# Four graph networks in one kernel: first loads in another sequence, score products of two lanes in one call, one bank for a late product

## The chip, the cores and the metric

The kernel runs on all 8 NeuronCores of one Trainium2 chip. Each core takes 8 of the 64 graphs. A time is the device time of the slowest core in microseconds (us); the metric is the median of several runs. Engines: PE is TensorE, ACT is ScalarE, DVE is VectorE, POOL is GpSimd, SP is SyncE, which issues transfers.

## The reference

A graph has 128 nodes with 256 features (x, 128 x 256) and a weighted adjacency matrix (adj, 128 x 128). Four layers follow one another, each as `x = layernorm(x + layer(x, adj))`:

```python
# L0: attention by neighbours, three diffusion steps
Xw = X @ Wv + bv;  sj = Xw @ aw[:d, 0];  si = Xw @ aw[d:, 0]
e = leaky_relu(sj[:, None, :] + si[:, :, None] + ab[0], 0.2)
alpha = A * exp(e);  T = alpha / (alpha.sum(-1, keepdims=True) + 1e-12)
for k in range(3):
    H = H + Xk @ Wk[k] + bk[k];  Xk = T @ Xk
out = relu(H)
# L1: 8 heads of 32, masked scores
Xp = X @ Wp[h] + bp;  Xc = Xp @ C[h].T
attn = tanh(A * (Xc @ Xp.T));  out = relu(concat(attn @ Xp))
# L2: one softmax weight per node
q, k = split(x @ W_qk.T);  w = softmax(sum((q @ k.T) / 8 * adj, -1), nodes);  out = w * (x @ W_v.T)
# L3: three graph convolutions
x = relu(adj @ (x @ W1) + b1);  x = relu(adj @ (x @ W2) + b2);  out = adj @ (x @ W3) + b3
```

## The kernel before

A core's 8 graphs are four lanes (l0 to l3) of two graphs (G = 2). Each engine has one program, written out by hand as a list of steps over lanes, and each step waits on semaphores that count the lanes that have passed a point. The engines meet only there. Nothing is scheduled at run time: an engine whose next step has to wait stops, with all that stands behind it.

PSUM has eight banks, two per lane. Lanes 0 and 1 are early: in layer L0 their side work (a_y2, a_si, a_rsum, a_rt) stands in `side`, the banks of lane 2 or 3. A product in near full precision is split: ACT copies an operand to a rounded high part, DVE subtracts it to get the low part, and PE adds three matmuls (`product`).

Steps of PE that are spoken of below: `start` and `start_bias` (the products of wv_cols with the attention vector), `a_y2` (X times the second weight, W_Y2, with two columns that carry the attention terms), `a_xw1` and `a_xw0` (X times W_Z and W_H, one call is half a lane, six matmuls), `a_si`, `a_rsum`, `a_rt` (turning and summing attention rows), `a_ty2` and `a_tz` (diffusion), `a_x1t` (a lane's rows turned for layer L1), `a_xpt`, `a_xp`, `a_xct` (heads), `a_scores`, `a_xht`, `a_xh` (attention), `b_` and `c_` steps (layers L2 and L3; `c_ax` is adj times the rows that enter L3, `c_wt` turns a lane's softmax weights). On DVE `a_scores` masks the products with adj in the same rows, `norm_stats`, `norm_aggr`, `norm_eps` and `norm_rows` normalize, `c_wsum` is the dot product of layer L2. `warm` is a set of matmuls of ones, whose result nothing reads. In the profile L350 to L352 are the three matmuls of `product`, L633 is `warm`, L640 `start`, L648 `start_bias`, L429 `a_si`, L436 `a_rsum`, L451 `a_ty2`, L465 the bias product, L473 `a_tz`, L491 `a_xct`, L499 `a_xp`, L515 `a_scores` of PE, L525 `a_xht`, L380 `c_ax` and `c_h2`, L562 `c_wt`; L860 and L855 are ACT's copies from PSUM and of weights, L880 its `a_y2`; on DVE L1195 is the masking, L1091 statistics, L1100 aggregates, L1098 the spacer, L1114 `norm_rows`, L1205 and L1208 `c_wsum`.

Of the kernel before, what the change touches and what calls it, by code (L numbers as in the profile page):

```python
# [23 lines left out]
P = 128  # L24
# [48 lines left out]
class Lane:  # L73
# [3 lines left out]
    def __init__(self, n, ps, sb):  # L77
# [81 lines left out]
def build(nc, x, xT, aT, wraw, wvT, bk, cT, out):  # L159
    with ExitStack() as ctx:  # L160
# [32 lines left out]
        chunk_loaded = [[sem(f"w{n}_chunk{c}_loaded") for c in range(C)] for n in range(2)]  # L193
        w_loaded = [None, None] + [sem(f"w{n}_loaded") for n in range(2, 8)]
# [16 lines left out]
        xt0_loaded = [sem(f"xt_loaded0_chunk{c}") for c in range(C)]  # L211
        xt_loaded = [None] + [sem(f"xt_loaded{n}") for n in range(1, LANES)]
# [43 lines left out]
        qak_ready = sem("qak_ready")  # L256
# [36 lines left out]
        def _(sp):  # L293
# [32 lines left out]
            load_adj(l1)  # L326
            load_x(l0)
            load_xt(l3)
# [18 lines left out]
        def _(pe):  # L347
# [51 lines left out]
            def side_is_free(t):  # L399

                if not t.early:
                    pe.wait_ge(trans_ready, t.n - LANES // 2 + 1)

# [5 lines left out]
            def a_y2(t, b):  # L409
                has_xa(t)  # L410
                side_is_free(t)
                rows_times(t.side[:, b, 0:Y2W], t.xa_hi, t.xa_lo, b, W_Y2, Y2W, True, True).then_inc(y2_mm, 1)

            def a_xw1(t, b, chunks=range(C)):
                has_xa(t, chunks)
                if t.n == 1:

                    pe.wait_ge(zb_sb, 1)
                if not t.early:

                    pe.wait_ge(y2_ready, t.at(1))
                rows_times(t.half(1, b), t.xa_hi, t.xa_lo, b, W_Z, D, b == 0, False, chunks)

            def a_si(t):

                pe.wait_ge(y2_ready, t.at(1))
# [28 lines left out]
            def a_xw0(t, b):  # L455
                has_xa(t)
                if t.n == 1:

                    pe.wait_ge(wva_sb, 1)
# [42 lines left out]
            def a_scores(t, k):  # L502

                if k == 0:

                    pe.wait_ge(xct_ready, t.at(1))
                    pe.wait_ge(xp_ready, t.at(1))
                else:

                    pe.wait_ge(score_ready, t.at(2, 1))  # L510
                for c in range(C):
                    for b in range(G):
                        for q in (2 * k, 2 * k + 1):
                            rows_q = slice(DH * q, DH * q + DH)
                            mm = pe.matmul(t.quarter(q % 2, c * G + b), t.xp_t[rows_q, c, b, :],  # L515
                                           t.xc_t[rows_q, c, b, :], start=True, stop=True)
                mm.then_inc(score_mm, 1)

            def a_xht(t, b):

                pe.wait_ge(attn_ready, t.at(2))
# [113 lines left out]
            def start():  # L635

                pe.wait_ge(wv_loaded, 16)
                for m in range(C):
                    for c in range(C):
                        mm = pe.matmul(l1.bank(0)[:, 2 * m:2 * m + 2], wv_t[:, c, m * P:(m + 1) * P], aw_c[:, :, c],  # L640
# [3 lines left out]
            def start_bias():  # L644

                pe.wait_ge(wv_loaded, 16)
                for c in range(C):
                    mm = pe.matmul(l1.bank(1)[:, 0:2], bv_c[:, c:c + 1].broadcast_to([P, P]), aw_c[:, :, c],  # L648
# [24 lines left out]
            a_xw1(l0, 1, [1])  # L673
            start()
            start_bias()
            warm(WARM[2])
# [6 lines left out]
            has_weights(2)  # L683
            a_si(l0)
            a_xw1(l1, 0)
            a_si(l1)
            a_xw1(l1, 1)
            has_bias_rows()
            a_xw0(l0, 0)
            a_rsum(l0)  # L690
            a_xw0(l1, 0)
            a_rsum(l1)
            a_rt(l0)
            a_xw0(l1, 1)
            a_rt(l1)
            a_y2(l2, 0)
            a_y2(l2, 1)
            a_y2(l3, 0)
            a_y2(l3, 1)
            a_ty2(l0)  # L700
            a_xw0(l0, 1)
            a_si(l2)
            a_xw1(l3, 0)
            a_si(l3)
            a_ty2(l1)
            a_tz(l0)
            a_rsum(l2)
            a_xw1(l2, 0)
            a_xw1(l3, 1)
            a_rsum(l3)  # L710
            a_rt(l2)
            a_tz(l1)
            a_xw0(l2, 0)
            a_xw1(l2, 1)
            a_ty2(l2)
            a_rt(l3)
            a_x1t(l0)
            has_c()
            a_xw0(l2, 1)
            has_weights(3)  # L720
            a_tz(l2)
            a_ty2(l3)
            a_xpt(l0)
            a_xw0(l3, 0)
            a_xw0(l3, 1)
            a_x1t(l1)
            a_tz(l3)
            a_xct(l0)
            a_xp(l0)
            a_xpt(l1)  # L730
            a_scores(l0, 0)
            a_x1t(l2)
            a_xp(l1)
# [792 lines left out]
```

## Time and profile before

| | |
|---|---|
| runs | 119.61, 119.90, 119.98 us; median 119.9 |
| the profiled execution | 118.45 us |
| its span, first to last instruction, slowest core | 116.7 us (all cores 116.0 to 116.7) |
| PE busy | 108.0 us, 93% |
| DVE busy | 83.5 us, 72% |
| ACT busy | 63.0 us, 54% |
| POOL busy | 18.1 us, 15% |

A busy time counts the stretch in which an engine has an instruction in flight. Matmuls overlap, so how often PE starts one says more than its busy share: a matmul of 256 columns lasts 0.28 us, while six of them start within 0.71 us.

### The profile page before, as it was taken

To read this page: it belongs to the slowest core of one execution; us is meant where nothing else is said; L and a number is where in the kernel's file an instruction comes from. 1 tells how busy PE (TensorE), PEld (TensorE's weight loads), DVE (VectorE), ACT (ScalarE), POOL (GpSimd) and SP (SyncE) were. 2 spreads that over 40 slices of the span, in tenths; PEclk is the share of its full clock that TensorE was granted. 3 is DMA by queue.
4 is the path that set the end of the run, shared out by engine and by line. 5 is a ranking of instruction groups with operands and counts; after the bars stand their busy time and mean duration, and the time that the engine had idled before them with its cause. 6 is when DMAs were issued, how large, how long until landed. Compare 5 with 4: busy or idle time off the path is not lost.

```text
span 116.7 us, 2478 instructions; the slowest of 8 cores (116.0 to 116.7 us)
## 1 busy us (share of the span) xinstructions
PE 108.0 (93%) x944; PEld 99.7 (85%) x944; DVE 83.5 (72%) x252; ACT 63.0 (54%) x142; POOL 18.1 (15%) x34
## 2 busy tenths in 40 slices
PE   5989999999999999999999999999989999999900
PEld 5989989999999997978987868989979999999700
DVE  0415895068866479944999999988989972479990
ACT  2715640733043557596958377138759687967200
POOL 6000700000302040200022020220130100014260
PEclk9999999999999999999999999999999999999996
DMA  2998999500000000000000000000000000002204
GB/s 73 208 263 249 336 268 191 189 0 3 0 0 6 0 0 8 0 0 6 0 0 0 6 0 0 0 0 6 3 0 0 0 6 0 0 0 87 93 15 164
DMA packets 5462, 6.35 MB, mean 54 GB/s; under 512 B 838, under 2 KB 4166, under 8 KB 5452
## 3 DMA queue, kind: packets, MB, share of 16 engines
q1 hardware_dynamic: 5020, 5.68, 16.8%
q10 hardware_dynamic: 432, 0.53, 2.0%
q8 instruction: 7, 0.11, 0.4%
q14 instruction: 3, 0.02, 0.1%
HBM read 5.16 MB, written 1.05 MB: 53 GB/s over the span
## 4 chain that ended last, share of the span: by engine, by line
PE 45%; DVE 28%; DMA 7%; ACT 5%; POOL 5%; issue 4%; SPq 2%; POOLq 1%; DVEq 0%
DMA w_raw<-in_wraw 7%; PE ps L350 5%; DVE space L1114 5%; PE ps L352 5%; PE ps L351 5%; POOL rs L1429 5%; DVE st L1091 4%; PE ps L380 4%; DVE space L1195 4%; PE ps L515 3%; PE ps L451 3%; PE ps L473 2%; DVE space L1244 2%; DVE space L1226 2%; PE ps L373 2%
## 5 line engine op out<-in xcount | busy, mean ns | idle before, releaser
L1429 POOL TENSOR_TENSOR rs<-ve,neg_half 128x2 f32<-128x2 f32 (+1 forms) x20 | 14.0, 701 | 85.4 <-DVE ve L1107 85.4
L350 PE MATMUL ps<-w_hi,split 128*128 128x256 f32 (+2 forms) x64 | 20.5, 320 | 0.0
L351 PE MATMUL ps<-w_lo,split 128*128 128x256 f32 (+2 forms) x64 | 18.9, 295 | 0.0
L352 PE MATMUL ps<-w_hi,split 128*128 128x256 f32 (+2 forms) x64 | 18.8, 294 | 0.0
L860 ACT ACTIVATE space<-ps 128x512 f32<-128x512 f32 x20 | 11.7, 596 | 11.8 <-PE ps L451 7.7
L1114 DVE TENSOR_SCALAR space<-space,mv,rs 128x256 f32<-128x256 f32 x32 | 11.9, 407 | 2.8 <-POOL rs L1429 2.5
L1091 DVE BATCH_NORM_STATS2 st<-space 128x6 f32<-128x256 f32 x32 | 12.4, 418 | 0.3
L350 PEld LDWEIGHTS ps<-w_hi,split 128*128 128x128 f32 x64 | 12.2, 191 | 0.3 <-issue 0.2
L351 PEld LDWEIGHTS ps<-w_lo,split 128*128 128x128 f32 x64 | 12.1, 190 | 0.2
L352 PEld LDWEIGHTS ps<-w_hi,split 128*128 128x128 f32 x64 | 12.1, 189 | 0.0
L1195 DVE TENSOR_TENSOR space<-ps,space 128x1024 f32<-128x1024 f32 x8 | 9.6, 1217 | 2.9 <-PE ps L515 2.9
L913 ACT ACTIVATE space<-space 128x1024 f32<-128x1024 f32 x8 | 8.4, 1056 | 3.9 <-DVE space L1195 3.8
L1080 DVE TENSOR_TENSOR split<-ps,split 128x512 fp32r<-128x512 f32 x12 | 8.2, 686 | 2.9 <-ACT split L860 2.9
L350 PE MATMUL ps<-split,w_lo 128*128 128x256 f32 x32 | 9.8, 307 | 0.1
L860 ACT ACTIVATE split<-ps 128x512 fp32r<-128x512 f32 x12 | 7.2, 598 | 3.6 <-PE ps L373 2.1
L380 PE MATMUL ps<-space 128*128 128x128 f32 x64 | 8.7, 279 | 0.4 <-ACT space L860 0.3
L352 PE MATMUL ps<-split,w_hi 128*128 128x256 f32 x32 | 9.0, 281 | 0.0
L351 PE MATMUL ps<-split,w_hi 128*128 128x256 f32 x32 | 9.0, 281 | 0.0
L1075 DVE TENSOR_TENSOR w_lo<-w_raw,w_hi 128x512 fp32r<-128x512 f32 (+3 forms) x11 | 6.5, 593 | 3.1 <-ACT w_hi L855 3.1
L515 PEld LDWEIGHTS ps<-space 32*128 32x128 f32 x128 | 7.3, 186 | 1.4 <-issue 0.8
L1238 DVE TENSOR_TENSOR split<-space,split 128x512 fp32r<-128x512 f32 x8 | 5.5, 687 | 4.2 <-ACT split L940 3.4
L515 PE MATMUL ps<-space 32*128 32x128 f32 x128 | 8.5, 283 | 0.0
(95 smaller groups left out, 241.6 us busy)
## 6 DMA issues: line engine op xcount, KB each, us to landing
w_raw<-in_wraw SPq DMA_DIRECT2D x5, 256.0 KB, 7.3
space<-in_x SPq DMA_DIRECT2D x4, 256.0 KB, 6.1
out<-space SPq DMA_DIRECT2D x8, 128.0 KB, 1.9
space<-in_xT SPq DMA_DIRECT2D x3, 256.0 KB, 7.5
space<-in_aT SPq DMA_DIRECT2D x4, 128.0 KB, 7.1
w_raw<-in_wraw SPq DMA_DIRECT2D x1, 384.0 KB, 7.0
wv_cols<-in_wvT ACTq DMA_DIRECT2D x1, 262.5 KB, 6.5
w_raw<-in_wraw ACTq DMA_DIRECT2D x2, 128.0 KB, 3.6
```

Of the source, the lines that this page charges most:

```text
L350: pe.matmul(dst, left[1], right[0], start=start, stop=False, skip_group_check=True)
L351: pe.matmul(dst, left[0], right[1], start=False, stop=False, skip_group_check=True)
L352: return pe.matmul(dst, left[0], right[0], start=False, stop=stop, skip_group_check=True)
L380: mm = pe.matmul(t.quarter(bank, c * G + b), rows[:, b, c * P:(c + 1) * P], t.adj[:, b, :], start=True, stop=True)
L515: mm = pe.matmul(t.quarter(q % 2, c * G + b), t.xp_t[rows_q, c, b, :], t.xc_t[rows_q, c, b, :], start=True, stop=True)
L860: act.activation(dst, t.bank(bank), copy).then_inc(ready, 1)
L913: act.activation(t.attn[:, q], t.attn[:, q], ACT.Tanh).then_inc(attn_ready, 1)
L1080: dve.tensor_tensor(dst, t.bank(bank), hi.bitcast(F32), ALU.subtract).then_inc(ready, 1)
L1091: op = dve.bn_stats(t.st[n][:, b, :], y[:, b, :])
L1114: op = dve.tensor_scalar(dst[:, b, :], y[:, b, :], t.mv[n][:, b, 0:1], t.rs[n][:, b:b + 1], ALU.subtract, ALU.mult)
L1195: dve.tensor_tensor(t.attn[:, 2 * k:2 * k + 2].rearrange("p q c b n -> p (q c) (b n)"), t.ps.rearrange("p q (c m) -> p (q c) m", c=C), adj ...
L1429: pool.tensor_tensor(t.rs[n][:, part], t.ve[n][:, part], neg_half[:, part], ALU.pow)\
```

## The change

The loads: lane 0's x, W_Z and W_Y2 come whole, no longer in two chunks each. W_H goes from SP's queue to ACT's, ahead of wv_cols, and the sequence on SP is another. PE's list then has four half products ahead of the first a_y2. The products of wv_cols go to lane 3's banks.

A late lane (2 or 3) puts both halves of a_y2 through one bank of its own, one after the other, with ACT's copy between them, and no longer waits for the early lane's attention there (a_si does). The bias product, which began the accumulation in bank 0, is now added last. `a_scores` takes two lanes in a call: an early and a late half of the heads, so that four strips of 32 rows are in use. `c_wsum` sums within the multiplication, one instruction per graph. The spacer instruction in `norm_aggr` is gone. The step lists of PE, ACT and DVE are rewritten throughout.

```diff
-        self.spacer = sb(f"spacer{n}", [1, G])
+    def heads(self, turn):
+        first = 2 * (turn ^ (self.n % 2))
+        return range(first, first + 2)
+    def masked(self, turn):
+        return 4 * (self.n // 2) + 2 * turn + self.n % 2 + 1
...
-            for c in range(C):
-                sp.dma_start(l0.xa_t[:, c], xT[0][:, c]).then_inc(xt0_loaded[c], 16)
-            for c in range(C):
-                sp.dma_start(w_raw[:, W_Y2 + c * Y2W:W_Y2 + c * Y2W + D], wraw[:, W_Y2 + c * D:W_Y2 + (c + 1) * D])\
-                  .then_inc(chunk_loaded[1][c], 16)
+            load_xt(l0)
             load_xt(l1)
-            load_weights(2)
+            sp.dma_start(w_raw[:, W_Y2:W_Y2 + C * D], wraw[:, W_Y2:W_Y2 + C * D]).then_inc(w_loaded[1], 16)
+            load_xt(l2)
             load_adj(l0)
-            load_xt(l2)
...
-                side_is_free(t)
-                rows_times(t.side[:, b, 0:Y2W], t.xa_hi, t.xa_lo, b, W_Y2, Y2W, True, True).then_inc(y2_mm, 1)
+                if not t.early:
+                    pe.wait_ge(y2_ready, (t.n - LANES // 2 + 1) * G if b == 0 else t.at(G, b))
+                bank = t.side[:, b] if t.early else t.side[:, 1]
+                rows_times(bank[:, 0:Y2W], t.xa_hi, t.xa_lo, b, W_Y2, Y2W, True, True).then_inc(y2_mm, 1)
...
-                if b == 0:
-                    both = bias_rows[:, 0:D].unsqueeze(1).broadcast_to([P, G, D])
-                    pe.matmul(t.bank(0).rearrange("p (b d) -> p b d", b=G), ones_r[:], both,
-                              start=True, stop=False, skip_group_check=True)
-                rows_times(t.half(0, b), t.xa_hi, t.xa_lo, b, W_H, D, False, False)
+                rows_times(t.half(0, b), t.xa_hi, t.xa_lo, b, W_H, D, b == 0, False)
+            def a_bias(t):
+                both = bias_rows[:, 0:D].unsqueeze(1).broadcast_to([P, G, D])
+                pe.matmul(t.bank(0).rearrange("p (b d) -> p b d", b=G), ones_r[:], both,
+                          start=False, stop=False, skip_group_check=True)
...
-            def a_scores(t, k):
-                if k == 0:
-                    pe.wait_ge(xct_ready, t.at(1))
-                    pe.wait_ge(xp_ready, t.at(1))
+            def a_scores(t, u, turn):
+                if turn == 0:
+                    pe.wait_ge(xct_ready, u.at(1))
+                    pe.wait_ge(xp_ready, u.at(1))
                 else:
-                    pe.wait_ge(score_ready, t.at(2, 1))
+                    pe.wait_ge(score_ready, u.masked(0))
                 for c in range(C):
                     for b in range(G):
-                        for q in (2 * k, 2 * k + 1):
-                            rows_q = slice(DH * q, DH * q + DH)
-                            mm = pe.matmul(t.quarter(q % 2, c * G + b), t.xp_t[rows_q, c, b, :],
-                                           t.xc_t[rows_q, c, b, :], start=True, stop=True)
+                        for lane in (t, u):
+                            for q in lane.heads(turn):
+                                rows_q = slice(DH * q, DH * q + DH)
+                                mm = pe.matmul(lane.quarter(q % 2, c * G + b), lane.xp_t[rows_q, c, b, :],
+                                               lane.xc_t[rows_q, c, b, :], start=True, stop=True)
...
-                for c in range(C):
-                    part = slice(W_Z + c * D, W_Z + (c + 1) * D)
-                    act.dma_start(w_raw[:, part], wraw[:, part]).then_inc(chunk_loaded[0][c], 16)
+                act.dma_start(w_raw[:, W_Z:W_Z + C * D], wraw[:, W_Z:W_Z + C * D]).then_inc(w_loaded[0], 16)
+                a, b = sections[2]
+                act.dma_start(w_raw[:, a:b], wraw[:, a - C * 2:b - C * 2]).then_inc(w_loaded[2], 16)
                 act.dma_start(wv_cols[:], wvT).then_inc(wv_loaded, 16)
...
-                dve.memset(t.spacer[:, graphs[0]:graphs[0] + 1], 0.0)
...
-                dve.scalar_tensor_tensor(t.qak, t.qk[:, :, 0:E], -E ** -0.5, t.ps[:, :, QKVW:QKVW + E],
-                                         ALU.mult, ALU.mult).then_inc(qak_ready, 1)
-                dve.wait_ge(qak_ready, t.at(1))
-                dve.reduce_sum(t.wsum[:], t.qak, AX_X).then_inc(wsum_ready, 1)
+                for b in range(G):
+                    op = dve.scalar_tensor_tensor(t.qak[:, b, :], t.qk[:, b, 0:E], -E ** -0.5,
+                                                  t.ps[:, b, QKVW:QKVW + E], ALU.mult, ALU.mult,
+                                                  accum_out=t.wsum[:, b:b + 1])
+                op.then_inc(wsum_ready, 1)
```

How the lists move is seen best in the instructions that each engine gets. A row is line, operation, output <- input, shape and count. First PE before, from the last of lane 0's a_xw1 to the first a_y2 (the row of 128 x 258); wv_cols are the operands of `start` and `start_bias`, ones those of `warm`:

```order
L352 MATMUL ps<-w_hi,split_0 128x256
L640 MATMUL ps<-wv_cols 128x2 x4
L648 MATMUL ps<-wv_cols 128x2 x2
L633 MATMUL ps<-ones 128x128 x3
L350 MATMUL ps<-w_hi,split_0 128x258
```

And PE after the change, over the same place, where a run of six rows (L351, L352, L353, twice) is a half product:

```order
L353 MATMUL ps<-w_hi,split_0 128x256
L643 MATMUL ps<-wv_cols 128x2 x4
L351 MATMUL ps<-w_hi,split_0 128x256
...
L353 MATMUL ps<-w_hi,split_0 128x256
L651 MATMUL ps<-wv_cols 128x2 x2
L351 MATMUL ps<-w_hi,split_0 128x256
...
L636 MATMUL ps<-ones 128x128 x3
L351 MATMUL ps<-w_hi,split_0 128x258
```

Ahead of wv_cols there is now one half product with W_H (a_xw0 of lane 0), between its two rows are two, and behind the second is one. The second place is where PE comes to the scores. Before, the scores of lane 0 (L515, eight matmuls a call) come ahead of a_x1t of lane 2 (L373) and of lane 1's a_xp and a_xct (L499, L491), and two calls of different lanes stand in one row of 16:

```order
L515 MATMUL ps<-space 128x128 x8
L373 MATMUL ps<-ident,space 128x128 x4
L499 MATMUL ps<-ident,space 128x128 x4
L491 MATMUL ps<-space,c_t 128x256 x2
L515 MATMUL ps<-space 128x128 x16
```

After it, lane 1's a_xp and a_xct (L501, L493) and lane 3's a_ty2 (L454) stand ahead of the first call (L518), and lane 3's a_xw0, bias product (L468) and a_tz (L475) between the two calls of lanes 0 and 1:

```order
L501 MATMUL ps<-ident,space 128x128 x4
L493 MATMUL ps<-space,c_t 128x256 x2
L454 MATMUL ps<-space 128x256 x2
L518 MATMUL ps<-space 128x128 x16
L374 MATMUL ps<-ident,space 128x128 x4
...
L468 MATMUL ps<-bias_rows,ones_r 128x512
L475 MATMUL ps<-space 128x256 x2
L518 MATMUL ps<-space 128x128 x16
```

Each row of 16 is now one call over two lanes. DVE's masks follow in pairs, and lane 3's first layer stands between them. DVE before the change, from the first mask (L1195) to the next pair; L1080 are low parts:

```order
L1195 TENSOR_TENSOR space<-ps,space 128x1024
L1098 MEMSET spacer 1x1
L1100 BN_AGGR mv_3<-st_3 128x2 x2
L1107 TENSOR_SCALAR ve_3<-mv_3 128x2
L1080 TENSOR_TENSOR split_1<-ps,split_1 128x512
L1114 TENSOR_SCALAR space<-space,mv_3,rs_3 128x256 x2
L1195 TENSOR_TENSOR space<-ps,space 128x1024 x2
```

And after it, from the first pair of masks (L1206) to the third mask:

```order
L1206 TENSOR_TENSOR space<-ps,space 128x1024 x2
L1091 TENSOR_TENSOR split_1<-ps,split_1 128x512
L1136 SCALAR_TENSOR_TENSOR space<-ps,space 128x512
L1102 BN_STATS st_3<-space 128x6 x2
L1110 BN_AGGR mv_3<-st_3 128x2 x2
L1117 TENSOR_SCALAR ve_3<-mv_3 128x2
L1206 TENSOR_TENSOR space<-ps,space 128x1024
```

Lane 3's first sum (L1136) and statistics (L1102) have moved behind the first masks.

## Rows read from the trace of the kernel before

**Rows 1.** The page's first lines: span, then busy us, share and instructions by engine.

```profile
span 116.7 us, 2478 instructions; the slowest of 8 cores (116.0 to 116.7 us)
...
PE 108.0 (93%) x944; PEld 99.7 (85%) x944; DVE 83.5 (72%) x252; ACT 63.0 (54%) x142; POOL 18.1 (15%) x34
```

**Rows 2.** Stretches: length, then busy us of PE, PEld, DVE, ACT, POOL, granted clock, DMA.

```profile
10.37:43.07 32.70, 32.58 (x242) 30.84 (x241) 21.82 (x60) 12.75 (x25) 4.82 (x5) 1.00 0.35 99
43.07:87.34 44.27, 42.92 (x464) 37.63 (x464) 38.23 (x109) 28.71 (x63) 5.96 (x9) 1.00 0.01 2
44.94:86.21 41.27, 40.18 (x436) 35.14 (x434) 36.02 (x100) 26.32 (x57) 4.83 (x7) 1.00 0.01 2
56.00:86.00 30.00, 29.15 (x298) 25.72 (x297) 28.20 (x87) 18.16 (x45) 4.14 (x6) 1.00 0.00 1
```

**Rows 3.** The chain that ended last, its longest early piece: start, duration, what.

```profile
3.07 8.21 DMA w_raw<-in_wraw
```

**Rows 4.** TensorE in order of time: start, duration, instruction, count, idle before it.

```profile
8.25 1.05 PE L640 MATMUL ps<-wv_cols 128*128 128x2 f32 x8 [0.35 <-DMA wv_cols<-in_wvT]
...
10.37 0.36 PE L350 MATMUL ps<-w_hi,split 128*128 128x258 f32 x1
```

**Rows 5.** TensorE in order of time, a half product and what follows it.

```profile
17.20 0.28 PE L350 MATMUL ps<-w_hi,split 128*128 128x256 f32 x1
...
17.91 0.50 PE L436 MATMUL ps<-ones,space 128*128 128x1 f32 x4
```

**Rows 6.** ScalarE's copy of W_H in order of time; the issue of wv_cols.

```profile
11.30 0.63 ACT L855 ACTIVATE w_hi<-w_raw 128x512 fp32r<-128x512 f32 x1 [0.86 <-DMA w_raw<-in_wraw]
...
L838 ACTq DMA_DIRECT2D wv_cols<-in_wvT x1: 452/452/452, 1.7 to 1.7; - x1
```

**Rows 7.** TensorE in order of time, lane 3's a_tz and what follows it.

```profile
39.38 1.03 PE L473 MATMUL ps<-space 128*128 128x256 f32 x4
40.25 1.03 PE L491 MATMUL ps<-space,c_t 128*128 128x256 f32 x4
```

**Rows 8.** TensorE in order of time, from lane 1's a_xp to the next scores.

```profile
44.91 0.60 PE L499 MATMUL ps<-ident,space 128*128 128x128 f32 x4
...
46.31 0.60 PE L515 MATMUL ps<-space 32*128 32x128 f32 x6
```

**Rows 9.** The loads of c_t by their line: issues, then issue to landing.

```profile
L336 SPq DMA_DIRECT2D c_t<-in_cT x4: 577/578/777, 10.4 to 12.5; - x4
...
DMA to landing us min/median/max: 4.6/4.7/5.0
```

**Rows 10.** L515 in the stretch; its weight loads; a_xht by line (busy, mean ns).

```profile
43.07:87.34 44.27, 8.47 (x128) 7.35 (x128) 1.00 0.01 2
...
L515 PEld LDWEIGHTS ps<-space x128: 181/187/187, 43.1 to 66.2; 32*128 32x128 f32 x128
...
L525 PE MATMUL ps<-space 128*32 128x128 f32 x128 | 4.3, 276 | 0.1
```

**Rows 11.** VectorE in order of time, its longest wait for scores.

```profile
54.21 1.23 DVE L1195 TENSOR_TENSOR space<-ps,space 128x1024 f32<-128x1024 f32 x1 [2.71 <-PE ps L515]
```

**Rows 12.** VectorE in order of time, a lane's first sum and its aggregates.

```profile
27.09 0.68 DVE L1126 SCALAR_TENSOR_TENSOR space<-ps,space 128x512 f32<-128x512 f32 x1
...
28.60 0.18 DVE L1100 BATCH_NORM_AGGREGATE mv<-st 128x2 f32<-128x6 f32 x1
...
28.70 0.15 DVE L1100 BATCH_NORM_AGGREGATE mv<-st 128x2 f32<-128x6 f32 x1
```

**Rows 13.** VectorE in order of time, the dot product of lane 0 and what follows.

```profile
68.98 0.29 DVE L1205 SCALAR_TENSOR_TENSOR space<-space,ps 128x128 f32<-128x128 f32 x1
...
69.51 0.68 DVE L1080 TENSOR_TENSOR split<-ps,split 128x512 fp32r<-128x512 f32 x1
```

**Rows 14.** The spacers by their line: ns min, median, max, first and last start.

```profile
L1098 DVE MEMSET spacer<- x20: 59/59/59, 28.6 to 112.3; 1x1 f32 x20
```

More of the change, by code:

```diff
@@ L673, in _ @@
             a_xw1(l0, 1, [1])
+            has_weights(2)
+            a_xw0(l0, 0)
             start()
+            a_xw1(l1, 0)
+            a_xw0(l0, 1)
             start_bias()
+            a_xw1(l1, 1)
             warm(WARM[2])
@@ L682, in _ @@
             a_y2(l1, 1)
-            has_weights(2)
             a_si(l0)
-            a_xw1(l1, 0)
+            a_xw0(l1, 0)
+            a_y2(l2, 0)
+            has_c()
             a_si(l1)
-            a_xw1(l1, 1)
+            a_xw0(l1, 1)
+            a_rsum(l0)
             has_bias_rows()
-            a_xw0(l0, 0)
-            a_rsum(l0)
-            a_xw0(l1, 0)
+            a_y2(l2, 1)
+            a_rt(l0)
+            a_y2(l3, 0)
+            a_bias(l0)
+            a_si(l2)
+            a_xw1(l2, 0)
@@ L692, in _ @@
             a_rsum(l1)
-            a_rt(l0)
-            a_xw0(l1, 1)
+            a_ty2(l0)
+            a_y2(l3, 1)
+            a_rsum(l2)
             a_rt(l1)
[L696 to L702, printed above, removed]
-            a_xw1(l3, 0)
[L704 to L709, printed above, removed]
@@ L710, in _ @@
-            a_rsum(l3)
-            a_rt(l2)
+            a_tz(l0)
+            a_ty2(l1)
+            a_rt(l2)
+            a_bias(l1)
+            a_xw1(l3, 0)
             a_tz(l1)
             a_xw0(l2, 0)
+            a_si(l3)
+            has_weights(3)
+            a_xw0(l2, 1)
             a_xw1(l2, 1)
             a_ty2(l2)
-            a_rt(l3)
[L717 to L721, printed above, removed]
+            a_x1t(l0)
@@ L722, in _ @@
+            a_xw1(l3, 1)
+            a_bias(l2)
+            a_x1t(l1)
+            a_tz(l2)
+            a_xpt(l0)
+            a_xpt(l1)
+            a_rsum(l3)
+            a_xct(l0)
+            a_xp(l0)
+            a_rt(l3)
+            a_xp(l1)
+            a_xct(l1)
             a_ty2(l3)
-            a_xpt(l0)
+            a_scores(l0, l1, 0)
+            a_x1t(l2)
+            has_weights(5)
             a_xw0(l3, 0)
             a_xw0(l3, 1)
-            a_x1t(l1)
+            a_bias(l3)
@@ L727, in _ @@
             a_tz(l3)
[L728 to L733, printed above, removed]
-            a_xct(l1)
-            a_scores(l0, 1)
-            a_scores(l1, 0)
+            has_weights(4)
+            a_scores(l0, l1, 1)
+            a_xpt(l2)
             a_x1t(l3)
-            a_xpt(l2)
+            a_xp(l2)
             a_xht(l0, 0)
             a_xht(l0, 1)
-            a_xp(l2)
+            a_xpt(l3)
+            a_xh(l0)
@@ L742, in _ @@
             a_xct(l2)
-            a_scores(l1, 1)
-            a_scores(l2, 0)
-            a_xh(l0)
-            a_xpt(l3)
-            a_scores(l2, 1)
+            a_xp(l3)
+            a_xct(l3)
+            has_weights(7)
+            a_scores(l2, l3, 0)
             a_xht(l1, 0)
             a_xht(l1, 1)
-            a_xp(l3)
-            a_xct(l3)
+            b_x2t(l0)
             a_xh(l1)
-            b_x2t(l0)
+            a_scores(l2, l3, 1)
+            b_qkv(l0, 0)
+            b_qkv(l0, 1)
@@ L875, in has_biases, with a_y2 @@
                 act.wait_ge(wv_loaded, 16)
[L877 to L880 removed]
+            def a_y2(t, b=None):
+                act.wait_ge(y2_mm, t.at(G, None if b is None else b + 1))
+                if t.early:
+                    act.activation(t.y2, t.side[:, :, 0:Y2W], copy).then_inc(y2_ready, G)
+                else:
+                    act.activation(t.y2[:, b], t.side[:, 1, 0:Y2W], copy).then_inc(y2_ready, 1)
             def a_exp(t):
```

365 lines of the change are left out of this document (178 added, 187 removed).

## The prediction

> **What bounds the kernel now.** I read the busy table first. TensorE is busy 108.0 of the 116.7 us of the span, VectorE 83.5 [rows 1]. Such shares hide stages, so next comes the table of stretches [rows 2]. From 10.37 to 43.07 TensorE is busy 32.58 of 32.70 us: there it alone sets the pace, and work taken out of it is time gained. From 56 to 86 us TensorE (29.15 of 30) and VectorE (28.20 of 30) are both nearly full: there, work taken from TensorE gains only what VectorE lets through. Before 10.37 TensorE waits for loads: the longest early piece of the chain of waits is a load of w_raw of 8.21 us [rows 3], and TensorE's list shows how the start ends, with the product of wv_cols at 8.25 (it waited for that load) and the first product a_y2 at 10.37 [rows 4]. I cut the kernel at three points: the first a_y2 (10.37), the first score matmul (43.07, L515), and the end of c_ax of lane 1 (87.34), the bounds of the first two stretches. After 87.34 the change takes out next to no work and swaps only neighbours: 29.4 us to the end of the span, taken as unchanged.
>
> **The start, up to the first a_y2.** The product of wv_cols now stands behind a half product with W_H, and behind it on TensorE stand three half products, besides L648's pair and the warming matmuls, before the first a_y2. Their price by rows: wv_cols, its pair and warming 2.12 (8.25 to 10.37 [rows 4]), three halves of six matmuls at 0.71 each (17.20 to 17.91 [rows 5]) 2.13: together 4.25 us after wv_cols has landed. When does it land? Now it is ACT's third transfer, issued at 1.7 [rows 6], and is there at 8.2, just ahead of its product [rows 4]. In the new order six whole loads go out first, three on each queue: x of lanes 0 and 1, W_Z, W_H, W_Y2 and wv_cols as the last on its queue. The same six loads stand first in the kernel before, in nine pieces, and the last of them, W_H, is there when ACT takes it up at 11.30 [rows 6]. So the bounds are 8.2 and 11.3. The nearest row is the second, as the bytes are the same; I take 0.7 off, half of the 1.4 us by which the last of them is issued earlier (1.7 instead of 3.07 [rows 3, 6]). That is 10.6, and the first a_y2 starts at 14.85 instead of 10.37: **+4.5 us**, bounds +2.1 (with 8.2) and +5.2. Not all of it is lost: TensorE does four half products in it (both a_xw0 of lane 0, both a_xw1 of lane 1) that now stand behind the first a_y2.
>
> **From the first a_y2 to the first score matmul.** TensorE bound, so I count its work. Out of the stretch go the four half products, 4 x 0.71 = 2.84. Behind the first score call go lane 3's two half products (1.42), its bias product (0.24, as 512 columns take twice a 256 wide matmul of 0.71 / 6 [rows 5]) and its a_tz (0.87, 39.38 to 40.25 [rows 7]): 2.53. Into it come lane 1's a_xp and a_xct, which the pairing needs first: 1.40, 44.91 to 46.31 [rows 8]. Sum 1.40 - 2.84 - 2.53 = **-4.0 us**. The bias product is the same matmul, first or last: 0. A late lane's second a_y2 waits until ACT has copied out the first. Between the two halves of lane 2 TensorE has an a_si, a half product and an a_rsum that cover the copy (0.71 and more against a copy of some 0.4, two thirds of the 0.63 of 512 columns [rows 6]); without this cover the two late lanes would cost some 0.6 each. The two half copies cost ACT a little more than one whole one; it is busy 54% [rows 1]. The product a_si of lane 1 now stands behind the wait for c_t, whose last load is issued at 12.5 and takes up to 5.0: 17.5 [rows 9]. On TensorE it comes behind six half products (five of a_y2, one of a_xw0, 6 x 0.71), some 4.3 us after the first a_y2 starts, at 19.1, so the wait is free; it bites if the first a_y2 comes before 13.2. The first score call then starts at 14.85 + 28.7 = 43.55.
>
> **From there to c_ax of lane 1**, 44.27 us now. The 64 score products are 128 matmul records, 8.47 us [rows 10]. Two heads run at once on two strips of 32 rows; in the new order two lanes' heads fill four. No row shows four row strips. Bounds: no gain, or the whole half. The nearest row is L525, which runs 128 records of the same width in four strips of 32 columns in 4.3 us [rows 10]; I take it: -4.2 us of TensorE work. Lane 3's 2.53 comes in, lane 1's 1.40 goes: -3.1 in all.
>
> A rule of the Trainium skill speaks against that gain: "TensorE: Matmul & The Clock Gate", section "LDWEIGHTS (loading the stationary operand)", says that a weight load costs by its columns, so that 32 rows take as long as 128. The trace agrees in that a load of 32 x 128 takes 187 ns [rows 10]. If such loads also went one by one, at 107 ns each (an estimate worked out from that page), 128 of them would take 13.7 us and pairing would be worth nothing; the eight calls take 8.47 here, so loads of two strips overlap already.
>
> What of the 3.1 us becomes time hangs on VectorE. From the first masking (44.94) to the end of lane 1's third normalization (86.21) it is busy 36.02 of 41.27 us [rows 2]. It gets lane 3's first sum, statistics and aggregates on top, 1.9 us (27.09 to 29.0, the end of the second aggregate and its epsilon [rows 12]). The dot product takes 0.53 us today (68.98 to 69.51 [rows 13]), tomorrow two instructions of half size with a built-in sum. No row shows that form; between 0.3 (two of 0.15, the shortest row here [rows 12]) and 0.58 (two as long as today's 0.29). I take 0.40, near the middle, so 0.5 us for four lanes. The spacers removed are 59 ns each, 20 of them [rows 14], but the second aggregate starts 0.10 after the first (28.60, 28.70 [rows 12]) although a spacer is recorded between them, while a single aggregate lasts 0.15 to 0.18: 0, at best 1.2. So VectorE needs 37.4 us of the stretch and leaves 3.9 of idling to save from, and TensorE offers 3.1. Part of that idling is a wait for score calls themselves (2.71 at 54.21 [rows 11]), which pairs shorten; but a pair waits for both lanes and hands VectorE two maskings at once. I take two thirds: **-2.0 us**, bounds 0 and -3.1.
>
> **Sum**: +4.5 - 4.0 - 2.0 = -1.5 us. The profiled execution took 118.45 us, its span 116.7; so 116.95 with a span of 115.2. The runs' median is 119.9, 1.45 above that execution, so by the median **118.4 us**. A measurement of this kernel can tell about 0.3% (0.36 us) from no change.
>
> **Rivals.**
> *The loads come as early as now* (8.2): +2.1 at the start, -4.0, and -2.0: -3.9, 116.0; the c_t wait takes what more there would be. For it: six transfers instead of nine. Against it: W_H and x of lane 1 are now in front of what must land.
> *VectorE is the bound of the paired stretch*, and pairing gives nothing there: +4.5 - 4.0 = +0.5, 120.4, slower. It is slower than before from the point where less than 0.5 of the 3.1 us gets through. For it: 28.20 of 30 busy from 56 to 86. Against: 5.3 us idle in the whole stretch. The Trainium skill's "TensorEngine Tiling (Array Packing)", section "PSUM Bottleneck", has this as a rule: packed matmuls move the bound to the engine that empties PSUM. The trace agrees in that one masking (1.23 us [rows 11]) lasts longer than a call of scores (8.47 over eight, 1.06 [rows 10]).
> *Four strips do not run at once*: the 3.1 us of saving become 1.1 of extra TensorE work, +4.5 - 4.0 + 1.1 = +1.6, 121.5.
> *The gains just cancel the late start*: the third stretch gives 0.1 to 0.9 us, within 0.3%, 119.9.
>
> **How the numbers follow.** Forecast 0.44, early loads 0.20, VectorE 0.20, strips 0.05, cancelled 0.11. Faster is the first two, 0.64; same 0.11; slower 0.25. The range goes from the early loads and somewhat below (115.8) to the VectorE rival and somewhat above (120.6); the strips and the tails lie outside. The forecast's own range is 117.4 to 119.4, 1 us either way for the landing and the third stretch.
>
> **What the changed profile would show.** The matmuls of wv_cols start near 10.6, the first a_y2 near 14.9, the score matmuls begin near 43.5 and their 128 records take about 4.3 us, c_ax of lane 1 ends near 85.8. The prediction is wrong if wv_cols lands at another time by over 1 us, if score records keep their 8.5 us, if TensorE shows new waits of over 1 us ahead of the scores, or if VectorE's idle time in the third stretch grows instead of shrinking.

## The result, and the profile after

The changed kernel takes 121.4 us (median of 4 runs, 120.98 to 122.08) where the kernel before takes 119.9 in the same session: ratio 1.0178, 95% interval 1.0114 to 1.0243. It is slower by 1 to 2.5%, and the time lies above the range of the prediction. Ratios here use the executions in which no die (four cores) ran at a lower clock than the other and which lie within 1.5% of the quickest of their kernel. The profiled execution took 120.98 us, close to its median, where that of the kernel before took 118.45, 1.45 under its own: so the profiles lie 2.5 us apart and the medians 1.5.

The first lines of the page after answer to [rows 1]: TensorE is busy 1.6 us less and VectorE 2.1, and the span is 2.5 us longer.

```profile
span 119.2 us, 2470 instructions; the slowest of 8 cores (117.5 to 119.2 us)
...
PE 106.4 (89%) x944; PEld 97.7 (82%) x944; DVE 81.4 (68%) x240; ACT 63.1 (53%) x144; POOL 18.1 (15%) x34
```

The chain that ended last answers to [rows 3]. Its longest early piece is now the load of wv_cols; behind it stands the list of TensorE, which answers to [rows 4]. Columns as there.

```profile
1.66 9.53 DMA wv_cols<-in_wvT
```

```profile
9.93 0.28 PE L353 MATMUL ps<-w_hi,split 128*128 128x256 f32 x1
11.23 1.11 PE L643 MATMUL ps<-wv_cols 128*128 128x2 f32 x8 [1.02 <-DMA wv_cols<-in_wvT]
...
13.42 0.41 PE L353 MATMUL ps<-w_hi,split 128*128 128x256 f32 x1
...
16.25 0.28 PE L353 MATMUL ps<-w_hi,split 128*128 128x256 f32 x1
...
17.16 0.36 PE L351 MATMUL ps<-w_hi,split 128*128 128x258 f32 x1
```

The reader is to see two things. The product of wv_cols starts at 11.23 behind an idle stretch, and the half products behind it take 0.41 us a matmul where the same form takes 0.28 later: the granted clock is 0.50 there, 1.2 GHz, as the table of stretches says (length, busy us of PE, PEld, DVE, ACT, POOL, then the granted clock). Its other rows are the stages cut as in [rows 2]:

```profile
12.20:15.00 2.80, 2.80 (x15) 2.80 (x15) 0.00 (x0) 0.35 (x2) 1.38 (x2) 0.50 1.06 306
17.16:45.31 28.15, 28.15 (x209) 26.58 (x208) 18.89 (x56) 12.54 (x26) 2.11 (x3) 1.00 0.16 43
45.31:89.38 44.07, 40.59 (x473) 35.47 (x473) 37.68 (x109) 27.68 (x61) 5.98 (x8) 1.00 0.01 2
89.38:119.20 29.82, 24.02 (x188) 22.66 (x186) 20.41 (x64) 16.78 (x46) 6.27 (x9) 0.98 0.11 36
```

| stage (us) | before | forecast | after | after - before |
|---|---|---|---|---|
| to the first a_y2 | 10.37 | 14.85 | 17.16 | +6.8 |
| to the first score matmul | 32.70 | 28.7 | 28.15 | -4.55 |
| to the end of c_ax of lane 1 | 44.27 | 42.3 | 44.07 | -0.2 |
| to the end of the span | 29.4 | 29.4 | 29.82 | +0.4 |

The sum is the 2.5 us. Some 0.4 of the 4.55 belongs to the profiled core: the second stage of the kernel before took 32.7 us on it and on core 0, and 32.3 on the other six. Over the eight cores the three later stages hardly differ (28.13 to 28.16, 44.05 to 44.08, 29.74 to 30.22). The first does: a_y2 begins between 15.3 and 17.2 us, where before it was 10.2 to 10.8 on every core. Half clock shows on four other cores too and there stands ahead of wv_cols, as on core 1, where x0 landed at 7.1:

```profile
8.00:11.00 3.00, 2.60 (x13) 2.63 (x13) 2.35 (x5) 1.57 (x4) 0.00 (x0) 0.52 0.97 305
```

In the third stage the scores are cheaper, as the row of L518 shows against [rows 10], each weight load as long as before; the dot product is cheaper too (against [rows 13], 0.36 us from its first start to the next instruction); but TensorE is idle 3.48 us instead of 1.35 (length less busy), and its list of waits says for what (line waited for: us, times, longest):

```profile
45.31:89.38 44.07, 4.69 (x128) 3.96 (x128) 1.00 0.01 2
```

```profile
L518 PEld LDWEIGHTS ps<-space x128: 181/187/187, 45.3 to 65.2; 32*128 32x128 f32 x128
```

```profile
70.17 0.22 DVE L1217 SCALAR_TENSOR_TENSOR space<-space,ps 128x64 f32<-128x64 f32 x1
70.31 0.08 DVE L1217 DVE_READ_ACCUMULATOR space<-space,ps 128x1 f32 x1
...
70.53 0.69 DVE L1136 SCALAR_TENSOR_TENSOR space<-ps,space 128x512 f32<-128x512 f32 x1
```

```profile
PE ps L374 <- DVE space L1124: 1.4, 2, 1.2
PE ps L518 <- ACT space L865: 0.9, 1, 0.9
PE ps L351 <- DVE split L1091: 0.5, 2, 0.3
```

In the kernel before the same list of the same stage has two entries:

```profile
PE ps L373 <- DVE space L1114: 0.3, 2, 0.2
PE ps L380 <- ACT space L860: 0.3, 1, 0.3
```

L374 is a turn of rows, here mostly lane 3's x1t, which waits for lane 3's first norm; L518 is the first score call of lanes 2 and 3, which waits for lane 3's copies.

### The profile page after: what moved, and what is told of

Same layout as the page of the kernel before. It is cut to its first block, busy times and chain, and to the rows that moved or that the text cites. A ratio compares the mean times of both kernels' runs of the same rounds, so it can differ in the third digit from the quotient of the medians.

```text
span 119.2 us, 2470 instructions; the slowest of 8 cores (117.5 to 119.2 us)
## 1 busy us (share of the span) xinstructions
PE 106.4 (89%) x944; PEld 97.7 (82%) x944; DVE 81.4 (68%) x240; ACT 63.1 (53%) x144; POOL 18.1 (15%) x34
## 4 chain that ended last, share of the span: by engine, by line
PE 52%; DVE 27%; DMA 8%; issue 4%; POOL 3%; ACT 2%; ACTq 1%; POOLq 0%; DVEq 0%
PE ps L351 8%; DMA wv_cols<-in_wvT 8%; PE ps L352 7%; PE ps L353 7%; DVE st L1102 5%; DVE space L1206 5%; DVE space L1124 4%; PE ps L381 3%; POOL rs L1441 3%; PE ps L493 3%; PE ps L454 3%; PE ps L518 3%; PE ps L475 3%; DVE space L1256 2%; DVE space L1238 2%
## 5 line engine op out<-in xcount | busy, mean ns | idle before, releaser
L351 PE MATMUL ps<-w_hi,split 128*128 128x256 f32 (+2 forms) x64 | 21.3, 333 | 1.8 <-DVE w_lo L1086 0.8
L353 PE MATMUL ps<-w_hi,split 128*128 128x256 f32 (+2 forms) x64 | 19.4, 304 | 0.0
L352 PE MATMUL ps<-w_lo,split 128*128 128x256 f32 (+2 forms) x64 | 19.4, 303 | 0.0
L865 ACT ACTIVATE space<-ps 128x512 f32<-128x512 f32 x20 | 11.6, 596 | 12.3 <-PE ps L454 6.4
L351 PEld LDWEIGHTS ps<-w_hi,split 128*128 128x128 f32 x64 | 12.6, 197 | 3.1 <-issue 1.7
L352 PEld LDWEIGHTS ps<-w_lo,split 128*128 128x128 f32 x64 | 12.7, 198 | 0.1
L353 PEld LDWEIGHTS ps<-w_hi,split 128*128 128x128 f32 x64 | 12.6, 197 | 0.0
L1102 DVE BATCH_NORM_STATS2 st<-space 128x6 f32<-128x256 f32 x32 | 12.3, 417 | 0.2
L1206 DVE TENSOR_TENSOR space<-ps,space 128x1024 f32<-128x1024 f32 x8 | 9.6, 1219 | 2.9 <-PE ps L518 2.8
L351 PE MATMUL ps<-split,w_lo 128*128 128x256 f32 x32 | 9.4, 292 | 0.1
L860 ACT ACTIVATE w_hi<-w_raw 128x512 fp32r<-128x512 f32 (+3 forms) x11 | 5.8, 529 | 6.1 <-DVE w_raw L1144 3.8
L353 PE MATMUL ps<-split,w_hi 128*128 128x256 f32 x32 | 9.0, 281 | 0.0
L352 PE MATMUL ps<-split,w_hi 128*128 128x256 f32 x32 | 9.0, 281 | 0.0
L381 PEld LDWEIGHTS ps<-space 128*128 128x128 f32 x64 | 7.8, 191 | 0.9 <-DVE space L1124 0.9
L948 ACT ACTIVATE split<-ps,wv_cols 128x256 fp32r<-128x256 f32 x16 | 6.7, 475 | 3.2 <-PE ps L353 2.3
L583 PE MATMUL ps<-w_lo,split 128*128 128x256 f32 x32 | 8.2, 285 | 0.0
```

Of the source, the lines that this page charges most:

```text
L351: pe.matmul(dst, left[1], right[0], start=start, stop=False, skip_group_check=True)
L352: pe.matmul(dst, left[0], right[1], start=False, stop=False, skip_group_check=True)
L353: return pe.matmul(dst, left[0], right[0], start=False, stop=stop, skip_group_check=True)
L381: mm = pe.matmul(t.quarter(bank, c * G + b), rows[:, b, c * P:(c + 1) * P], t.adj[:, b, :], start=True, stop=True)
L583: pe.matmul(dst, hi[:, c, b, :], w_low, start=start and c == 0, stop=False, skip_group_check=True)
L865: act.activation(dst, t.bank(bank), copy).then_inc(ready, 1)
```

## The experiments

Since the start scatters over cores and executions and the later stages do not, each experiment is read by its stages; the ratio to the kernel before stands beside them.

**The order of TensorE's first products** (changed kernel):

```diff
 a_xw0(l0, 0)
-start()
 a_xw1(l1, 0)
 a_xw0(l0, 1)
-start_bias()
 a_xw1(l1, 1)
+start()
+start_bias()
```

> The changed kernel, with the three half products that stand behind the products of wv_cols on TensorE's queue (a_xw1 of lane 1 twice, a_xw0 of lane 0's second) put ahead of them. Theory: in the changed kernel TensorE idles until wv_cols has landed (8.65 to 11.23 us on the profiled core) and has 4.4 us (at half clock 5.9 us) of work behind it before the first a_y2 matmul; with three products of 0.71 us ahead of the wait, the first a_y2 comes 1.7 to 2.4 us earlier, at about 15.0 instead of 17.16, and every later stage keeps its length (28.15, 44.07 and 29.8 us): about 119.3 us. Rival: the first a_y2 is held by its own weights (W_Y2 landed at 9.9 us) or by x1 (7.5 us) and their splits rather than by wv_cols: less than 0.5 us earlier.

Measured: 1.0197 (1.0125 to 1.0269); first a_y2 at 15.2 to 15.6 on the three best cores, 16.2 to 19.8 on the rest. The theory missed. On the best cores the products now run before wv_cols' own, which starts at 12.4 to 12.7, 1.5 us and more behind its landing; from there to the first a_y2 it is 2.86 us on every core, where the changed kernel has some 4.3 at full clock. What is saved behind wv_cols is spent ahead of it.

**Paired scores lane by lane** (changed kernel): the loop over the two lanes moved outside those over c and b.

> The changed kernel with the same score matmuls at the same four places, but all of one lane's before the other's, so that two row strips alternate instead of four. Theory (VectorE paces the stretch from the first scores to the c_ax of lane 1): the 128 records take 7.3 to 8.5 us again instead of 4.4, and yet the stretch grows by under 1 us from 44.07; time within 1 us of the changed kernel. Rival (TensorE paces it): the stretch grows by 2.5 to 4 us.

Measured: 1.0406 (1.0351 to 1.0462). The third stage is 46.08 on all cores, 2.0 longer, and the score records are busy 2.2 us longer:

```profile
43.00:91.00 48.00, 6.89 (x128) 6.15 (x128) 1.00 0.01 2
```

Both forecasts missed, but the rival is nearer: nine tenths of what the strips save TensorE counts in time. The four strips are worth 2.0 us at their places.

**Splits of weights 6 and 7 moved into idle time** (changed kernel):

```diff
 (ScalarE)  a_zed(l1)
+           split_weights(7); split_weights(6)
 (VectorE)  a_trans(l3)
+           lo_of_weights(7); lo_of_weights(6)
            a_scores(l0, 0)
```

with the same calls removed further down.

> The changed kernel, with the splits of weights 6 and 7 taken out of the stretch behind the first scores: ScalarE's two copies into its idle time behind a_zed of lane 1 (30.9 to 35.7 us), VectorE's two low parts (0.58 us each) into its idle time just before the first scores (44.1 to 46.5 us). Theory (VectorE paces the stretch): 0.9 to 1.2 us shorter than 44.07, about 120.3 us. Rival (TensorE or a chain of handovers paces it): under 0.3 us.

Measured: 1.0164 (1.0083 to 1.0245); the third stage keeps 44.02 to 44.06. VectorE has 1.08 us less to do in it than in the changed kernel (36.60 against 37.68) and the time doesn't notice: these two low parts are not on what bounds the stage. That holds for them and not for all of VectorE's work, as the next experiment shows.

```profile
44.73:88.76 44.03, 40.52 (x472) 35.46 (x472) 36.60 (x107) 26.65 (x59) 5.61 (x8) 1.00 0.01 2
```

**The dot product in two instructions, as before** (changed kernel).

> The changed kernel with the dot product as it was: one product over both graphs, then a reduction, instead of two products that accumulate. Theory: 0.53 us of VectorE per lane instead of 0.28 to 0.36, three lanes of it in the stretch that VectorE paces: 0.4 to 0.7 us slower. Rival: the accumulated form saves nothing on the path, within 0.2 us.

Measured: 1.0242 (1.0186 to 1.0299); third stage 44.39 to 44.42, so the accumulated form saves 0.33 us there, a little under the theory. This piece of VectorE's work is on the path.

**Lane 3's products ahead of the first scores** (changed kernel):

```diff
-a_scores(l0, l1, 0)
-a_x1t(l2)
-has_weights(5)
 a_xw0(l3, 0); a_xw0(l3, 1); a_bias(l3); a_tz(l3)
+a_scores(l0, l1, 0)
+a_x1t(l2)
+has_weights(5)
```

with lane 3's sum and statistics on VectorE and its a_zed on ScalarE moved to match.

> The changed kernel with lane 3's last products before its first sum (a_xw0 twice, bias product, a_tz) ahead of the first paired scores on TensorE, its sum and statistics ahead of the first masks on VectorE, and lane 3's a_zed ahead of lane 2's x1_hi on ScalarE. Theory (the pairing's gain was lost in the wait of lane 3's x1t for its norm, 1.35 us at 52.0, and what follows from it): the first scores come 2.3 to 2.6 us later, the stretch behind them is 3.3 to 4 us shorter, net 0.8 to 1.4 us. Rival (the wait moves to the masks of lanes 0 and 1, which come later): net within 0.3 us or a loss.

Measured: 1.0497 (1.0445 to 1.0549). The second stage is 30.66, 2.5 longer, as expected; the third isn't shorter but 44.3 at best, 45.1 to 46.4 on the other seven, which all have half clock behind the first scores. The waits on the best core:

```profile
PE ps L518 <- DVE space L1206: 2.8, 1, 2.8
PE ps L518 <- ACT space L865: 0.9, 1, 0.9
...
PE ps L374 <- DVE space L1124: 0.2, 1, 0.2
```

The wait of x1t shrinks from 1.4 to 0.2, and one of 2.8 us comes: the second turn of a pair has to wait until both lanes' banks are masked. In the changed kernel lane 3's 2.7 us of products lie between the turns and cover that; their price is lane 3's late norm. So the pair asks for a cover of two maskings, and here either choice costs.

**The first loads.** The change alters their size (x0, W_Z and W_Y2 whole) and their sequence (x1 ahead of W_Y2, W_H ahead of wv_cols, on another queue). Undone together, with wv_cols' products ahead of W_H's on TensorE and the splits of ScalarE and VectorE in the old order, and the wait for c_t moved to the first a_xct:

```diff
 (SyncE)    x0, two chunks; W_Y2, two chunks; x1; W_H; adj0; x2
 (ScalarE)  W_Z, two chunks; wv_cols
 (TensorE)  a_xw1(l0, ..); start(); start_bias(); warm; a_y2(l0 and l1); a_si(l0); a_xw1(l1, 0); a_xw0(l0, 0); ..
```

> The changed kernel with the loads of the kernel before (x0, W_Z and W_Y2 in two chunks each, wv_cols third on ScalarE's queue, W_H fourth on SP's), with the products of wv_cols ahead of those of W_H on TensorE, and the wait for c_t moved down to the first a_xct; paired scores, banks, bias product and dot product stay as changed. Theory (the loss lies in the first loads): the first a_y2 at 10.2 to 10.8 us on every core as before, first scores at about 41.5 (28.15 plus four products of 0.71 that now stand behind it), 44.07 and 29.8 us behind: span 115.3, time 118.5, faster than the kernel before by 1 per cent. Rival (the changed sequence isn't the cause and later waits take it back): the stretch up to the first scores grows to 33 us or more, time 120 or more.

> The changed kernel with only x0 and W_Z loaded in two chunks of 128 KB again, each with its own semaphore; order of the queues as changed. Theory (the first products wait for a whole load, and on cores where it lands after about 6.8 us TensorE falls to half clock): first products at about 5.2 us on every core, no half clock in the products ahead of wv_cols, first a_y2 at 14.6 to 15.7 on all cores instead of 14.7 to 18.5, about 1 to 2 us off the time. Rival (size of the load doesn't matter, the chip's memory is merely shared): first a_y2 still spread up to 17 or more, time within 0.5 us.

> The changed kernel with the sequence of loads and of TensorE's first products as before (W_Y2 ahead of x1, wv_cols ahead of W_H), but x0, W_Z and W_Y2 still loaded whole. Theory (size and sequence each cost, and the slowest core pays the size): first a_y2 at 10.1 to 10.8 us on the cores whose first load lands early, at 13.5 to 15.5 with half clock on those where it lands after 6 us; 31.0 us or more to the first scores; time 121 to 123. Rival (the sequence is all of the loss): 10.2 to 10.8 us on every core, time 119.

Two edits of the kernel before ask for each price alone:

> The kernel before with one edit: W_H on ScalarE's queue ahead of wv_cols instead of on SP's. Theory (the place of wv_cols in its queue sets the start): wv_cols lands 1.5 to 2.5 us later than at 7.4 to 8.5, the first a_y2 comes as much later, the 32.3 to 32.7 us behind it stay: 121.5 to 122.3 us. Rival (all loads share one rate, and the place in a queue hardly matters): under 0.7 us later.

> The kernel before with one edit: x0 and W_Z each loaded whole (256 KB) instead of in two chunks. Theory (whole first loads leave TensorE idle past its warming products): x0 and W_Z land at 4.9 to 7.4 us instead of 3.8 to 5.0 for the first chunk, with the scatter between cores of the changed kernel; on cores above 6.8 us the products behind run at half clock; first a_y2 0.3 us later on the quickest core and 2 to 3 us later on the slowest: 121 to 123 us. Rival (the wait for wv_cols hides it): first a_y2 unchanged within 0.3 us on all cores, 119.9 us.

First a_y2 in us on cores 0 to 7 of the profiled execution, and the ratio to the kernel before:

```
kernel (size, sequence)            0    1    2    3    4    5    6    7    ratio (95%)
before (chunks, as before)        10.3 10.7 10.8 10.4 10.4 10.3 10.2 10.2
changed (whole, changed)          15.7 17.0 16.2 17.2 16.0 15.4 16.6 15.3  1.0178 (1.0114-1.0243)
e5 (chunks, as before)            10.6 10.8 10.8 10.5 10.5 10.7 10.8 10.3  0.997  (0.9916-1.0024)
e6 (x0, W_Z in chunks, changed)   15.4 16.0 16.1 15.3 16.0 16.2 18.8 16.0  1.029  (1.022-1.036)
e12 (whole, as before)            14.8 10.6 13.5 14.5 15.5 10.7 11.0 14.8  1.0358 (1.0239-1.0478)
e10 (before + W_H first)          11.5 12.0 11.5 12.4 11.4 12.9 11.8 13.9  1.0346 (1.0253-1.044)
e11 (before + x0, W_Z whole)      14.2 10.1 10.3 15.5 14.5 10.2 10.5 14.2  1.0309 (1.02-1.0417)
```

With both undone (e5) the start is that of the kernel before, and the rest of the change shows: 31.03 us to the first scores on five cores against 32.30 to 32.74 before, 44.07, 29.8 to 30.2. Its spans, 115.2 to 117.2, straddle the forecast of 115.3; three cores ran at half clock behind the first a_y2 and took 1.45 us longer to their first scores. Undone alone, neither helps: e6 (which leaves W_Y2 whole) and e12 are no better than the changed kernel. The theory of e6 missed in time: half clock is granted on one core of eight ahead of a_y2 instead of five, but that core is the latest of all, and the others still start the products of wv_cols at 11 us and later. e12 has the start that its theory gave (five cores late, the others at 10.6 to 11.0), and its time, 124.1 by the median, lies above the 121 to 123 of the theory.

Each alone spoils the kernel before: e10 lets wv_cols land at 9.0 to 10.2, 1.1 to 2.2 us later than the same cores have it in the profile before, and e11 leaves four cores as they were and makes four 4 to 5 us late. Both cost more than their theories said (123.6 us by the median in either). Which cores are late, and how many, changes: in five further executions of e11 one to four cores have spans of 118.9 to 122.7 us where the rest have 115.3 to 117.7. What x1 ahead of W_Y2 and TensorE's own new order add wasn't tried apart.

In the profile of e11 the whole x0 comes at 4.6 on core 1 and at 6.1 on core 0, seen as the idle time ahead of ScalarE's first copy (core 0 first); and core 0's clock behind it is at half:

```profile
6.07 0.42 ACT L869 ACTIVATE split<-space 128x256 fp32r<-128x256 f32 x1 [2.91 <-DMA space<-in_xT]
```

```profile
4.59 0.42 ACT L869 ACTIVATE split<-space 128x256 fp32r<-128x256 f32 x1 [1.43 <-DMA space<-in_xT]
```

```profile
8.00:10.00 2.00, 2.00 (x12) 2.00 (x11) 0.42 (x1) 0.42 (x1) 0.00 (x0) 0.50 0.92 307
```

The Trainium skill, "Perfetto Trace Analysis", section "DMA Optimizations", has a rule either way: larger transfers use the bandwidth better, and split ones may let work start sooner. At this start the second holds, as e11 shows: with x0 and W_Z whole the kernel before is 1.03 times slower.

**TensorE kept busy while it waits.** In the changed kernel, 18 instead of 10 warming products; and, in the version e5, four, two, none and again four ahead of wv_cols' products:

```diff
+warm(4)          (two in e13, none in e14, four in e9 and e15)
 start()
 start_bias()
```

> The changed kernel with 18 instead of 10 warming products at the start, so that TensorE is busy to about 6.7 us instead of 5.0. Theory (half clock follows idle time in the wait for the first whole loads): where x0 and W_Z land by 7.4 us the products behind run at full clock, and the slowest core's first a_y2 comes about 1 us earlier; cores with early loads lose up to 0.2 us. Rival (the loads alone set the start): slowest core's first a_y2 as in the changed kernel, 17.0 to 18.5.

> The version with the loads as before and the rest as changed, with four more warming products (0.8 us) ahead of the products of wv_cols, so that TensorE is busy while it waits for them. Theory (in the version without them three of eight cores fell to half clock behind an idle 0.5 to 0.9 us there and lost 1.45 us, and the slowest core sets the time): no half clock before the first scores on any core, first a_y2 by 10.9, 31.0 us to the first scores, 44.07 and 29.8 behind: spans of 115.3 to 116.2, time 118.3 to 119.0, faster than the kernel before by 0.8 to 1.2 per cent. Rival (half clock there follows from something else): some cores again 1.45 us longer, time 119.5.

> The version with loads as before and the rest as changed, with two warming products (0.4 us) ahead of the products of wv_cols. Theory (half clock follows the idle wait there, which is 0.5 to 0.9 us): fewer cores of the eight with 1.45 us more than without, no core later than 11.0 at its first a_y2: 118.3 to 119 us. Rival (the cover brings a lower clock to a whole die later): a die at 0.81 behind 18 us, 120 us.

> The version with loads as before and the rest as changed, once more, on the same chip as those with a cover. Theory: 117.9 us where no core falls to half clock, 119.0 to 119.5 where some do; never a whole die at 0.81. Rival: a die at 0.81 here too, so that the cover isn't its cause.

> The version with four warming products ahead of the products of wv_cols, on the same chip as those with two and none. Theory (the lower clock of a die belonged to that chip): spans of 115.3 to 116.2 on all cores, 118.3 to 118.8 us. Rival (it belongs to the cover, with TensorE busy without a gap from 5 us on): one die at 0.81 from about 18 to 32 us, its cores 2 us longer, 120 us.

Measured: e7 1.0129 (1.0068 to 1.0191), first a_y2 at 15.0 to 16.6 on all cores, and no core's clock falls to half behind the warming products, where in the changed kernel's profile five of eight do. That agrees with the theory, though waits of 0.3 to 1.3 us for wv_cols stand in e7 without half clock. The latest first a_y2 is 0.6 us earlier instead of 1, from one profile each, and the ratio's interval overlaps that of the changed kernel, so the gain in time is not shown.

e9 has no ratio: in every execution the cores of one die took about 2 us longer, in the profile at a granted clock of 0.81 from about 18 to 33 us; its other die has spans of 115.8 to 116.2, the forecast being 115.3 to 116.2. On another chip e15, the same kernel, kept full clock there, so the cover alone doesn't bring that lower clock; what did is open. There: e13 0.9922 (0.9863 to 0.998), e14 0.9939 (0.9881 to 0.9996), e15 0.9941 (0.9895 to 0.9988). With two products no core of the profiled execution loses time behind the wait (31.04 to 31.07 to the first scores on all); without, core 5, which waited 1.21 us for wv_cols, has half clock behind it and needs 32.4, and three more need 31.4 to 31.7 at full clock. With four, one core needs 31.45, at full clock too. Rows of e5, core 2 (it waited 0.90 us for wv_cols) and then core 3 (it did not), show what is lost, and those of e13 the second and third stage on its slowest core:

```profile
11.00:14.00 3.00, 3.00 (x15) 3.00 (x15) 1.37 (x3) 0.95 (x2) 0.99 (x2) 0.50 0.97 299
```

```profile
11.00:14.00 3.00, 3.00 (x27) 3.00 (x27) 1.54 (x4) 1.51 (x3) 2.17 (x2) 1.00 0.99 330
```

```profile
11.23:42.28 31.05, 31.05 (x233) 29.46 (x232) 21.06 (x58) 13.96 (x29) 4.01 (x5) 1.00 0.34 94
42.28:86.36 44.08, 40.53 (x472) 35.40 (x472) 37.69 (x109) 27.71 (x61) 5.99 (x8) 1.00 0.01 2
```

So the version with the old loads, everything else of the change and two products of cover beats both kernels, the one before by 0.8% (0.2 to 1.4). By the ratios it is open whether the cover earns any of that: the intervals of none, two and four overlap, and without it the same kernel gave 0.997 in one session and 0.994 in the other. The spans of single cores speak for it: of the executions in these ratios, 9 of 13 without cover (both sessions) have a core over 116.8 us, and 4 of 18 with two or four.

## Why the prediction was wrong, point by point

The forecast of the span was -1.5 us and the profiles show +2.5. Of the 4.0 us between, the start brings 2.3, the third stage 1.8 and the tail 0.4, and the second stage gives 0.55 back. So two terms of the sum failed, the start first.

**The start, +4.5, is the step that failed**; on the profiled core it was +6.8, past the bound of +5.2. (The load of [rows 3] was misread on the way: it is W_H's, which lands at 11.3, behind the first a_y2, and the start before waited for wv_cols.) The order of events was right (wv_cols lands late, 4.25 us behind it; on core 0, at full clock, 11.32 to 15.69, 4.37). Three things were not seen. The landing of wv_cols, taken as 10.6 from the bytes, is 10.9 to 12.3 over the cores, 11.2 on the profiled one. The clock was taken as full: on the profiled core the work behind wv_cols took 5.93 us, because 3.4 us of it ran at 1.2 GHz, behind idle TensorE time. And the size of the loads was given no price, only their count and issue time: e11 prices it, on the kernel before, at nothing on four cores and 4 to 5 us on four, and the slowest core sets the time. The prediction worked from one core's landings where before all eight agreed within 0.6 us, and took that agreement along. It is the agreement of one execution: in a later session the kernel before took 118.3 to 118.8 us where no core's span was over 117.0, and 119.6 to 120.0 where one or more had 117.8 to 118.2, which is where the median of 119.9 lies.

**The second stage, -4.0**, was right: 28.15 against 28.7, with TensorE busy all the time, so neither the wait for c_t nor the single bank of a late lane nor the bias product added last cost time that shows; none of the three was undone apart. The whole of it isn't gain, as four half products only moved ahead of the first a_y2. With the old loads (e5) the stage falls from 32.3 to 31.03 us on cores at full clock: 1.3 us.

**The third stage, -2.0**, was mis-sized, within its bounds, and came to -0.2. The scores did nearly what was forecast: busy 8.47 to 4.69 us, and e2 shows 2.0 us of it as time. It was given back as waits: TensorE's busy time fell by 2.33 us and its idle time rose by 2.13. The sentence that a pair waits for both lanes and hands over two maskings at once named the reason; its price was set at a third of the gain and was nearly all of it. VectorE was forecast to get 1.4 us more work in its part of the stage; over the whole stage it has 0.55 less (38.23 to 37.68), among other things because lane 3's statistics and aggregates ran behind 43.07 before, too. Its idle time grew from 6.04 to 6.39 us, which the prediction had named as a sign of being wrong. e8 shows the wait that lane 3's products cover; that the same trade accounts for all of the rest (the wait for lane 3's copies, 0.9) wasn't tried apart.

**The rivals.** VectorE as the bound gave the third stage its size (no gain) by a wrong reason: VectorE lost 1.08 us of work in e3 without effect, and what the waits show is when VectorE hands over (1.4 us for x1t, 2.8 us in e8), not the sum of its work. The rival of strips that don't run at once comes nearest in time, 121.5, by luck. The strips ran at once: each weight load takes 187 ns as before, and yet 128 of them with their matmuls take 4.69 us. The Trainium skill, "TensorE: Matmul & The Clock Gate", section "The mechanism", says that a weight load for another row group overlaps with running matmuls; e2 against the changed kernel (6.89 to 4.69 us) agrees. The price of the dot product, 0.40 us a lane, was close to the measured 0.36.

**The tail**, taken as unchanged, is 0.4 longer. Its reordering wasn't tried apart.

## What to carry to other kernels

Price a first load by when its last byte is there on the slowest core, and by what TensorE does until then: a start that agrees on eight cores may do so only because its pieces are small. Where work is paired to save an engine's time, ask what the partner engine gets in one piece, and what is left to run meanwhile. When two edits touch one wait, undo both before judging either: here each alone looked useless.

## What the runs showed that was not expected

At full clock the second and third stage of the changed kernel repeat within 0.1 us over the cores and over the profiles that leave them alone, while the start of one execution differs by 1.6 (e7) to 5.4 us (e11) over its cores: in e7 the whole x0, first on its queue, lands at 4.8 us on one core and 7.4 on another. Half clock followed waits of TensorE as short as 0.4 and 0.9 us (e5, core 2) and 0.4 us twice (core 4), while core 5 waited 1.1 us in one piece and kept its clock; where it came behind the first a_y2, it cost 1.4 to 1.5 us.
